# One transfer per graph for rows and results, and a reordered prologue, in a two-layer graph attention kernel

**Profiler page.** The page is one execution under the profiler, slowest core; times in us unless marked ns, Lnnn a source line. Parts: engine busy times, 40 slices in busy tenths (PEclk is TensorE's granted clock), DMA queues, the critical chain, the costliest instruction groups (busy, mean ns, idle before and its releaser), DMA issues.

```text
span 1093.5 us, 38356 instructions
## 1 busy us (share of the span) xinstructions
PE 985.4 (90%) x13888; PEld 653.5 (60%) x13888; DVE 865.6 (79%) x4435; ACT 875.8 (80%) x1865; POOL 879.0 (80%) x905
## 2 busy tenths in 40 slices
PE   1799888899899899899989999999999999999966
PEld 0456555666656566566556666666666666676643
DVE  4679777877788788788768888888888878888762
ACT  3479888898888789789878888888888878888762
POOL 1148788787888789888989999898899878998982
PEclk9999999999999899899989999999999999999975
DMA  8129898877889999878778889779978779776673
GB/s 272 65 51 174 171 180 157 166 154 157 156 168 174 177 175 182 174 158 175 156 124 155 170 159 157 126 147 166 170 142 163 135 131 171 118 140 128 123 132 95
DMA packets 457021, 166.60 MB, mean 152 GB/s; under 512 B 404609, under 2 KB 456833, under 8 KB 456833
## 3 DMA queue, kind: packets, MB, share of 16 engines
q1 hardware_dynamic: 456832, 164.15, 78.4%
HBM read 38.28 MB, written 25.17 MB: 58 GB/s over the span
## 4 chain that ended last, share of the span: by engine, by line
PE 43%; DMA 17%; POOL 17%; ACT 9%; issue 6%; SPq 4%; DVE 4%; POOLq 0%; DVEq 0%; ACTq 0%
DMA probsT<-probs 16%; PE ps_qk L824 16%; PE ps_v L824 14%; PE ps_o L890 5%; PE ps_turn L815 5%; POOL probs L367 4%; POOL probs L361 4%; ACT scores L502 4%; POOL scores L348 4%; PE ps_s L874 3%; SPq L274 2%; POOL y L373 2%; POOL rstd L337 2%; ACT qk L492 1%; ACT scores L509 1%
## 5 line engine op out<-in xcount | busy, mean ns | idle before, releaser
L645 DVE CUSTOM_DVE_ANT_0 scores<-ps_s,bias 128x128 f32<-128x128 f32 x1536 | 343.0, 286 | 1.3 <-issue 0.8
L824 PE MATMUL ps_qk<-hT,w 128*128 128x512 f16 x1152 | 271.7, 381 | 0.0
L502 ACT ACTIVATE scores<-scores,log_top 128x128 f32<-128x128 f32 x768 | 237.2, 391 | 1.1 <-POOL log_top L355 0.7
L367 POOL TENSOR_TENSOR probs<-scores,probs 128x768 f16<-128x768 f32 x128 | 210.7, 1646 | 27.4 <-ACT probs L517 22.2
L824 PE MATMUL ps_v<-w,hT 128*128 128x384 f16 x1152 | 222.0, 341 | 0.0
L361 POOL TENSOR_TENSOR probs<-scores,probs 128x768 f16<-128x768 f32 x128 | 211.0, 1649 | 5.5
L348 POOL TENSOR_TENSOR scores<-scores,top 128x768 f32<-128x768 f32 x128 | 188.3, 1471 | 19.3 <-DVE top L645 19.3
L824 PEld LDWEIGHTS ps_qk<-hT,w 128*128 128x128 f16 x1152 | 113.7, 99 | 124.9 <-issue 4.5
L890 PE MATMUL ps_o<-vals,probsT 128*128 128x33 f16 x4608 | 138.7, 179 | 50.6 <-DMA probsT<-probs 50.5
L890 PEld LDWEIGHTS ps_o<-vals,probsT 128*128 128x128 f16 x4608 | 131.4, 97 | 61.8 <-DMA probsT<-probs 55.8
L824 PEld LDWEIGHTS ps_v<-w,hT 128*128 128x128 f16 x1152 | 117.5, 102 | 73.6 <-issue 14.0
(11 more groups left out here) (63 smaller groups left out, 1426.7 us busy)
## 6 DMA issues: line engine op xcount, KB each, us to landing
x<-y SPq DMA_DIRECT2D x32, 384.0 KB, 4.3
xin<-x SPq DMA_DIRECT2D x16, 768.0 KB, 5.7
out_dram<-y SPq DMA_DIRECT2D x32, 384.0 KB, 4.8
xin<-in_x_dram SPq DMA_DIRECT2D x15, 768.0 KB, 6.4
adj_in<-in_adj_dram SPq DMA_DIRECT2D x32, 256.0 KB, 6.0
probsT<-probs SPq DMA_TRANSPOSE x256, 4.0
scores<-in_L_gnn_Wq_dram SPq DMA_DIRECT2D x2, 576.0 KB, 6.5
scores<-in_L_gnn_Wk_dram SPq DMA_DIRECT2D x2, 576.0 KB, 6.8
```

The source lines that it names most:

```text
L367: nc.gpsimd.tensor_tensor(probs[:, k % 2, 1, SHIFTED:HEADS], scores[:, k % RING, SHIFTED:HEADS], probs[:, k % 2, 0, SHIFTED:HEADS], ALU.su ...
L502: ins = nc.scalar.activation(t, t, ACT.Exp, bias=log_top[:, k % RING, j:j + 1])
L645: ins = nc.vector.tensor_tensor_reduce(scores[:, k % RING, h, :], ps_s[:, j, P * u:P * (u + 1)], bias[:, k // BG % 2, k % BG, :], SCALES[l ...
L824: ins = nc.tensor.matmul(dst, stationary(a, t), moving(b, t), start=(row is None and t == 0 and n == 0), stop=(t == KT - 1 and n == 2))
```

**Old kernel.**

- median of 3 runs: 1099.31 us
- profiled execution, span: 1095.23 us, 1093.5 us
- busy PE, DVE, ACT, POOL: 985.4, 865.6, 875.8, 879.0 us
- chain that ended last: PE 43%, DMA 17%, POOL 17%, ACT 9%, issue 6%, SPq 4%
- waits of PE for `probsT` by DMA, 100 to 540 us: 38.9 us in 14 (longest 3.8)
- the same, 560 to 1040 us (layer 1): 8.2 us in 8 on PE's weight loads
- busy PE and DMA share, 660 to 760 us (layer 1): 98.32 us, 0.84
- DMA transposes, issue to landing: min 3.6, median 4.0, max 9.5 us

**Reference program.**

```python
def layer0(h, adj):                      # h: (64, 128, 384)
    q, k, v = (split_heads(h @ W + b) for W, b in ((Wq, bq), (Wk, bk), (Wv, bv)))
    scores = einsum('bhqd,bhkd->bhqk', q, k) / sqrt(32) + beta * adj[:, None]
    scores = where(adj[:, None] > 0, scores, -9e15)
    return merge_heads(einsum('bhqk,bhkd->bhqd', softmax(scores), v))

def layer1(h, adj):
    q, k, v = h @ Wq.T, h @ Wk.T, h @ Wv.T + bv          # split into 12 heads of 32
    scores = einsum('bqhd,bkhd->bhqk', q, k) * 384**-0.5 + (adj + adj)[:, None]
    p = softmax(where(any(scores != 0, -1, keepdims=True), scores, -inf))
    return merge_heads(einsum('bhqk,bkhd->bqhd', nan_to_num(p), v)) @ Wo.T + bo

x = x + layer0(maximum(layernorm(x), 0), adj)
x = x + layer1(maximum(layernorm(x), 0), adj)
```

**Patch.** Rows are loaded one graph at a time, eleven passes ahead, each on its own semaphore (24 buffers); a result is stored when its graph is done. Adjacency stays in blocks of four. In the prologue graphs 0 to 3 are normalised in pairs and turned into four separate banks of `ps_s` (graphs 4 to 7 into the same banks in steps 1 and 2), weights are fetched in the order of first use, and PE starts on the first weight and the first graph's rows. The low halves of five weights move from DVE to POOL; for each ACT makes a scaled copy more. The value bias is loaded into two partitions, and two operations replace four. Blank lines are left out.

```diff
-LOAD, STAT, ROOT, TURN, SPLIT = 12, 9, 6, 5, 4
+LOAD, STAT, ROOT, TURN, SPLIT = 11, 9, 6, 5, 4
 SCORE, EXP, LOW, ATTEND, LATE, STORE = 4, 5, 6, 7, 8, 9
 W_Q, W_K, W_V, W_O = range(4)
+FETCHED = [2, 0, 1, 5, 3, 4, 6]
 DMA = 16
...
@@ -183,6 +185,10 @@
         def rows_of(k):
             return xin[:, k // BG % BLOCKS_IN, k % BG, :]
+        def turned(k):
+            return ps_s[:, k % BG, 0:D] if k < 2 * BG else ps_turn[:, 0:D]
         def hT_of(k, part):
...
+            def load_rows(k):
+                layer, at = layer_of(k), k % GRAPHS
+                if k >= BLOCKS_IN * BG:
+                    before = k - BLOCKS_IN * BG
+                    sp.wait_ge(s_out if layer_of(before) else s_sum, before % GRAPHS + 1)
                     sp.nop(nofuse=True)
-                if layer_of(BG * b) == 1:
-                    for n in range(2):
-                        sp.wait_ge(s_store[n], DMA * (at // BG + 1))
-                        sp.nop(nofuse=True)
-                sp.dma_start(xin[:, b % BLOCKS_IN, :, :],
-                             rows_in[layer_of(BG * b)][at:at + BG].rearrange("g n m -> n g m")) \
-                    .then_inc(s_x[b % BLOCKS_IN], DMA)
+                if layer == 1:
+                    sp.wait_ge(s_store[at % RING], DMA * (at // RING + 1))
+                    sp.nop(nofuse=True)
+                sp.dma_start(rows_of(k), rows_in[layer][at]).then_inc(s_x[k % (BLOCKS_IN * BG)], DMA)
...
+                if n == RING:
+                    sp.wait_ge(s_w_lo, 1)
+                elif n == RING + 1:
+                    sp.wait_ge(s_w_lo, 2)
+                elif n == RING + 2:
+                    sp.wait_ge(s_w_low, 1)
                 sp.dma_start(stage(n).rearrange("p (t n) -> p t n", t=KT),
-                             weights[n].rearrange("(t p) n -> p t n", p=P)).then_inc(s_w[n % RING], DMA)
+                             weights[FETCHED[n]].rearrange("(t p) n -> p t n", p=P)).then_inc(s_w[n % RING], DMA)
             def store(k):
                 layer, at = layer_of(k), k % GRAPHS
-                sp.wait_ge(s_out if layer else s_sum, at + 2)
+                sp.wait_ge(s_out if layer else s_sum, at + 1)
                 sp.nop(nofuse=True)
-                sp.dma_start(rows_out[layer][at:at + 2].rearrange("g n m -> n g m"), y[:, k % RING:k % RING + 2, :]) \
-                    .then_inc(s_store[k // 2 % 2], DMA)
+                sp.dma_start(rows_out[layer][at], y[:, k % RING, :]).then_inc(s_store[k % RING], DMA)
             def turn_probs(k, part, first, last):
...
             with nc.allow_non_contiguous_dma(reason="384 biases, once"):
                 for n, b in enumerate((q_bias, k_bias)):
                     sp.dma_start(qk_bias[:, n, :], b.rearrange("(m p) -> p m", p=P)).then_inc(s_small, DMA)
-            for dst, src in ((rows32[:, 0, :], v_bias), (v_row[:, :], v1_bias), (o_row[:, :], o_bias)):
+            for row in (0, HD):
+                sp.wait_ge(s_consts, 5)
+                sp.dma_start(rows32[row:row + 1, 0, :], v_bias.unsqueeze(0)).then_inc(s_small, DMA)
+            for dst, src in ((v_row[:, :], v1_bias), (o_row[:, :], o_bias)):
                 sp.dma_start(dst, src.unsqueeze(0).to_broadcast([P, D])).then_inc(s_small, DMA)
             load_adj(0)
-            load_rows(1)
-            load_weight(3)
-            load_rows(2)
+            for k in range(BG, 2 * BG):
+                load_rows(k)
             load_adj(1)
-            for n in range(RING, len(weights)):
+            for n in range(3, len(weights)):
                 load_weight(n)
             def step(t):
-                if (t + LOAD) % BG == 0 and t >= 0 and layer_of(t + LOAD) is not None:
-                    load_rows((t + LOAD) // BG)
+                if t + LOAD >= 2 * BG and layer_of(t + LOAD) is not None:
+                    load_rows(t + LOAD)
                 if t % BG == 0 and BG <= t and layer_of(t + BG) is not None:
                     load_adj(t // BG + 1)
-                if t % 2 == 0 and layer_of(t - STORE - 1) is not None:
-                    store(t - STORE - 1)
+                if layer_of(t - STORE) is not None:
+                    store(t - STORE)
                 if layer_of(t - LOW) is not None:
                     turn_probs(t - LOW, 1, s_lo_first, s_lo_last)
                 if layer_of(t - EXP) is not None:
                     turn_probs(t - EXP, 0, s_hi_first, s_hi_last)
             program(step)
-            for n in range(2):
-                sp.wait_ge(s_store[n], DMA * PASSES // 4)
+            for n in range(RING):
+                sp.wait_ge(s_store[n], DMA * PASSES // RING)
                 sp.nop(nofuse=True)
...
                                     base=0, pattern=[[1, P]], channel_multiplier=-1).then_inc(s_consts, 1)
+            nc.gpsimd.memset(rows32[:, 0, :], 0.0).then_inc(s_consts, 1)
+            def first_normaliser(k):
+                n = slice(k, k + 2)
+                pool.wait_ge(s_mean, k + 2)
+                nc.gpsimd.tensor_scalar(neg_mean[:, 0, n], mean_var[:, 0, n, 0], -1.0, 0.0, ALU.mult, ALU.add) \
+                    .then_inc(s_neg, 1)
+                nc.gpsimd.tensor_scalar(var_eps[:, 0, n], mean_var[:, 0, n, 1], EPS, 1.0, ALU.add, ALU.mult) \
+                    .then_inc(s_ln, 1)
+                pool.wait_ge(s_ln, k + 1)
+                nc.gpsimd.tensor_tensor(rstd[:, 0, n], var_eps[:, 0, n], half_neg[:, 0:2], ALU.pow).then_inc(s_ln, 1)
+                pool.wait_ge(s_ln, k + 2)
+                pool.wait_ge(s_neg, k // 2 + 1)
+                pool.nop(nofuse=True)
+                nc.gpsimd.tensor_tensor(neg_mean[:, 0, n], neg_mean[:, 0, n], rstd[:, 0, n], ALU.mult) \
+                    .then_inc(s_rstd, 1)
+            def weight_low(n):
+                pool.wait_ge(s_w_hi, n + 1)
+                pool.wait_ge(s_w_16, n - 1)
+                nc.gpsimd.tensor_tensor(flat(w16[:, FETCHED[n], 1, :, :]), stage(n), flat(w16[:, FETCHED[n], 0, :, :]),
+                                        ALU.subtract).then_inc(s_w_low, 1)
             def normaliser(k):
-                b, count = k // BG % 2, k // BG + 1
+                b, count = k // BG % 2, k // BG + 2
...
-            normaliser(0)
-            pool.wait_ge(s_small, 6 * DMA)
...
                 if t < 0:
-                    if t == -2:
-                        normaliser(BG)
-                elif layer_of(t) == 0:
+                    return
+                if t == 0:
+                    normaliser(BG)
+                if t < RING:
...
@@ -448,12 +476,18 @@
             def weight_high(n):
                 act.wait_ge(s_w[n % RING], DMA * (n // RING + 1))
-                nc.scalar.activation(flat(w16[:, n, 0, :, :]), stage(n), ACT.Copy, scale=WSCALE).then_inc(s_w_hi, 1)
+                nc.scalar.activation(flat(w16[:, FETCHED[n], 0, :, :]), stage(n), ACT.Copy, scale=WSCALE) \
+                    .then_inc(s_w_hi, 1)
+            def weight_scaled(n):
+                act.wait_ge(s_w_hi, n + 1)
+                nc.scalar.activation(stage(n), stage(n), ACT.Copy, scale=WSCALE).then_inc(s_w_16, 1)
             def normal_rows(k):
                 b, r = k // BG % 2, k % BG
-                act.wait_ge(s_rstd, k // BG + 1)
+                act.wait_ge(s_rstd, k // 2 + 1 if k < BG else k // BG + 2)
                 if k >= 2:
...
+            weight_high(0)
             normal_rows(0)
+            normal_rows(1)
+            rows_high(0)
+            weight_high(1)
+            rows_high(1)
+            normal_rows(2)
+            normal_rows(3)
+            rows_high(2)
+            weight_high(2)
+            rows_high(3)
+            weight_scaled(2)
             def step(t):
+                if t < 0:
+                    return
                 if t == 0:
                     act.wait_ge(s_qk_bias, 1)
                 exps = layer_of(t - EXP) is not None
                 late = layer_of(t - LATE)
-                if layer_of(t + SPLIT) is not None:
+                if t >= RING and layer_of(t + SPLIT) is not None:
                     rows_high(t + SPLIT)
-                if 0 <= t + SPLIT < len(weights):
-                    weight_high(t + SPLIT)
-                if layer_of(t + TURN) is not None:
+                if t >= RING and layer_of(t + TURN) is not None:
                     normal_rows(t + TURN)
+                for k in {2: (4, 5), 3: (6, 7)}.get(t, ()):
+                    rows_high(k)
                 if layer_of(t) == 0:
                     values_high(t)
                     if exps:
                         exp_last(t - EXP)
                     qk_high(t, 0)
                     qk_high(t, 1)
+                    if t < RING:
+                        weight_high(t + 3)
+                        weight_scaled(t + 3)
+                    for k in {1: (4, 5), 2: (6, 7), 3: (8,)}.get(t, ()):
+                        normal_rows(k)
                     if exps:
...
+                if 2 <= k <= 13:
+                    dve.wait_ge(s_mean, k - 1)
```

(176 more changed lines are left out.)

4 lines of the change are left out of this document (removed).

**After the run.** The edit saved 5.5% of the run time.

The kernel after takes 1037.85 us (median of 4 runs, 1033.1 to 1039.31), the kernel before 1099.65 us beside it; the ratio is 0.9446 (95% interval 0.9393 to 0.9499), 61.8 us less. The profiled executions span 1036.3 and 1093.5 us, 57.2 us apart.

The account below looks back on a forecast made before the run. Layer 0 was held by transposes behind bulk transfers, with DMA 0.90 busy limiting the gain, and layer 1 by PE, 98% busy. The sum was 1099 - 13 (opening) - 27 (layer 0) - 1 (layer 1) = 1058 us, range 1034 to 1086.

Parts of the forecast that it names:

- the opening: Prologue: PE's first value product starts near 16 us instead of 32.34, some 3 us given back; net 13 us saved.
- layer 0: Layer 0's steady state: spreading rows over steps takes back half of 1.0 us per pass over some 60 passes, 27 us saved.
- the 4.1 us that four passes lost: Layer 0: four passes take 30.3 us against 26.2 undisturbed, lost where transposes run behind rows, adjacency and results.
- That discount: Layer 0: only half the loss taken back, as DMA engines 0.90 busy leave a pass about 6.8 us at full share.
- Layer 1: Layer 1: PE is 98% busy, which leaves 1 or 2 us to save; 1 us entered the sum.
- the 3 us that steps 0 to 3 were to give back: Prologue steps 0 to 3: ACT's second weight copy and more rows in each cost some 3 us of 16 us.
- The way to the slower side: Every step: extra transfers delay a transpose by 0.5 us; 128 steps cost 64 us against 13 saved, 1150 us; slower 0.05.

**Why the prediction was right on the whole, and wrong in two of its terms.**

The forecast was 1058 us in a range of 1034 to 1086, and 1037.85 us was measured. The direction and the place were right. The saving was forecast as 41 us and came to 57.2 us between the two traces, and its parts miss on opposite sides: the opening gave 1.7 us instead of 13, layer 0 52.2 us instead of 27. That the time lay within the range was partly luck: with the 13 us of the opening on top of what layer 0 gave, it would have been some 1027 us, below the range.

**The main cause.** An attend is PE's product of values and turned probabilities. In each fourth step the kernel before issued 1408 KB of rows, adjacency and results within about two microseconds, on the same queue as the transposes of the probabilities. The first transpose issued behind them took 7.7 us on average to land, where the median of all is 4.0, and PE's attend waited for it; ACT waited too, until `probs` came free. With the smaller, evenly spread row loads and stores put alone into the kernel before, it took 1036.98 us against 1098.52 us, all of the measured gain. With the same small transfers issued back to back at the old moments it took 1098.45 us, and the waits of PE and ACT for turned probabilities (38.4 and 27.3 us between 100 and 540 us) were those of before (38.9 and 27.4 us). From the first of the bulk issues to the landing of the transpose it was 10.5 us there and 10.4 us before, though seven issues stood ahead instead of three; with 640 KB ahead it was 7.9 us. So neither the size of a transfer, nor the number of issues, nor the new prologue made the gain; the spreading of bytes over the steps did. The Trainium skill, "DMA: Bandwidth & Descriptors", section "Queues, rings and completion order", says that each DMA engine consumes the descriptors of an issuer's queue in ring order. By that rule a transpose stands behind whatever was issued ahead of it on the same queue, however it is cut; the bunched kernel agrees, with its 10.5 against 10.4 us.

**What a late attend cost.** It cost more than its wait. At an even pace of 6.54 us the 64 passes of layer 0 would take 418.6 us; before, they took 64 us more, and PE's waits for turned probabilities make 44.6 us of that. The rest goes with TensorE's clock: behind an attend that had waited 1.91 us a value product took 3.06 us instead of 1.63, and its pass 8.22 us instead of 6.54. Over 100 to 540 us the granted clock was 0.95 before, 0.95 with the bunched transfers and 1.00 after. The forecast counted the 4.1 us that four passes lost as the wait alone; 2.4 us of it were.

**Layer 0: right mechanism, mis-sized.** I read the loss as 1.0 us per pass (7.6 against 6.54) and then took only half of it back (over 60 passes that is 30 us, not the 27 that I wrote), because the DMA engines were 0.90 busy and a pass would need 0.9 of 7.6, some 6.8 us, at full share. That discount was the step that failed. The halving had no row behind it: even a floor of 6.8 us would have left 0.8 us per pass to save. The passes came to 6.73 us each (430.5 us over 64), 0.82 us less than the 7.54 of before. The DMA share rose to 1.05 between 300 and 400 us, and the queue's work kept its sum, 856 against 857 us. A share that passes one can't be a ceiling at one, so no floor of a pass can be worked out from it. The Trainium skill, "Perfetto Trace Analysis", section "Identifying the Most-Contended Engine", calls occupancy misleading for DMA, since there are 16 engines, and looks at the utilization of HBM instead; this trace agrees. The wait rows were the better witness: nearly all of the wait went.

**Layer 1.** One or two microseconds were forecast from a PE that was 98% busy; 3.1 came, and the waits of PE's weight loads for turned probabilities there fell from 8.2 to 0.6 us.

**The opening: start right, what follows wrong.** PE's first value product was to start near 16 us, from 32.34, and it started at 16.65. The failed step was the 3 us that steps 0 to 3 were to give back. They took 39.2 us (16.65 to 55.81) where they had taken 26.4 us, and of the 15.7 us by which PE started earlier 1.7 were left at the first attend. I had counted ACT's added operations as busy time and not asked who stands behind them. Step 0 lost 1.2 us: four graphs' statistics on DVE stood ahead of the key halves, and PE could not reuse its bank until 25.8 us. Steps 1 to 3 lost 11.5 us: ACT copied a weight twice (1.15 and 1.16 us) ahead of normalising the next graphs' rows; the turns of those rows stood on PE in front of the next step's products and sat idle 3.41 us each time. With ACT's rows put ahead of its copies, nothing else changed, these three steps took 8.4 us less, the first attend moved from 80.89 to 72.26 us and the kernel took 1025.79 us. No run shows how the rest divides. PE's early start itself brought little: the kernel before with the new transfers alone, its first attend at 82.36 us, took 1036.98 us.

**Clock.** Part of the loss in the opening was the clock. Between 31 and 45 us PE was busy 7.58 us of 14 and the granted clock was 0.86, between the two levels of 1.2 and 2.4 GHz; one value product of nine matmuls took 2.73 us, against 1.63 in the kernel before at a clock of 1.00. With ACT's rows ahead, the first two idle stretches were 1.16 us and the clock of that stretch was 1.00; the third was 2.37 us, and the product behind it took 2.70 us again. The Trainium skill, "TensorE: Matmul & The Clock Gate", section "HAM oscillation — how this bites in real kernels", says that gaps in PE's work let the clock fall so that the work behind them runs slow; this trace agrees.

**The way to the slower side.** It was that the extra transfers would hold back a transpose in every step. They did not: between 100 and 540 us PE waited 8 times, 5.2 us in all, and in a typical step of layer 0 no attend waits.

**What to carry to other kernels.**

Where latency-critical transfers share a queue with bulk ones, add up the bytes that one step issues ahead of them, and spread the bulk evenly over the steps; cutting a block without spreading it brought nothing here. Count a wait of TensorE with the slower clock behind it. In a prologue an early start is worth only what reaches the first steady step: follow each operation that is added to an engine to whoever stands behind it in order, above all an engine that must turn or copy for the next step. A DMA share near one is not by itself a bound; look at who waits for a transfer, and how long.

**What the runs showed of the hardware that was not expected.**

- The mean busy share of the DMA engines can pass one (1.05 over 100 us) at 194 GB/s, and the kernel got faster there.
- Four times as many row transfers of a quarter of the size cost the DMA queue nothing: 856 us of work against 857 us. Row loads landed in 3.2 us (192 KB) instead of 6.4 us (768 KB). The Trainium skill, "DMA: Bandwidth & Descriptors", section "Rules for kernel authors", advises at least 1 MiB per DMA for the highest bandwidth. Here 192 KB transfers spread over the steps were the faster choice, since the latency of other transfers was what counted, and the measurement decides; the same transfers bunched gained nothing.
- Cutting a bunch of 1408 KB from three transfers into seven left the time from its first issue to the landing of the transpose behind it as it was, 10.5 against 10.4 us: the landing got 2.0 us shorter and the issuing 2.5 us longer.
- The gains of row loads (54 us) and stores (21 us) do not add up (61.5 us): either one shortens the same queue in front of the same transposes.
